# Experts of the first mixture: the product of gate and up kept in PSUM instead of an SBUF tile

## The diff under test

The multiply writes its product over the up half in PSUM, ScalarE and VectorE cut the two 16-bit halves from there, the SBUF tile for the product is gone, and the release of a PSUM half to the part after next is the low half's semaphore in place of the multiply's.

```diff
-        hid = sb("hid", [P, 2, n_col]) if gated else None
...
-        left = hid_done if gated else hid_lo_done
...
                     if gated:
-                        ins = nc.scalar.activation(to, hid[:, part % 2, :], ACT.Copy)
+                        ins = nc.scalar.activation(to, ps_u[:, part % 2, 0:n_col], ACT.Copy)
...
                     if gated:
-                        ins = nc.vector.tensor_tensor(lo, hid[:, part % 2, :], hi, ALU.subtract)
+                        ins = nc.vector.tensor_tensor(lo, ps_u[:, part % 2, 0:n_col], hi, ALU.subtract)
...
-                                nc.vector.tensor_tensor(hid[:, ch % 2, :], act_g[:, ch % 2, :], ps_u[:, ch % 2, 0:n_col],
+                                nc.vector.tensor_tensor(ps_u[:, ch % 2, 0:n_col], act_g[:, ch % 2, :], ps_u[:, ch % 2, 0:n_col],
                                                         ALU.mult).then_inc(hid_done, 1)
...
                     if CK * m + ch >= 2:
 
-                        pe.wait_ge(left, CK * m + ch - 1)
+                        pe.wait_ge(hid_lo_done, CK * m + ch - 1)
```

## The program it belongs to

```python
C = int(T * F_C / E)                       # 1024
topk_weight, topk_idx = jax.lax.top_k(scores, C)
xg = flat_x[topk_idx]
g = jnp.einsum('ecd,eid->eci', xg, Wg)
u = jnp.einsum('ecd,eid->eci', xg, Wu)
h = jax.nn.gelu(g, approximate=False) * u
eo = jnp.einsum('eci,edi->ecd', h, Wd)
eo = eo * topk_weight[..., None]
flat_out = jnp.zeros_like(flat_x).at[topk_idx.reshape(-1)].add(eo.reshape(-1, d))
```

## Baseline

| | us |
|---|---|
| median of 3 runs | 2178.97 |
| profiled execution | 2168.92 |
| its span | 2167.2 |
| TensorE matmul busy | 1694.7 (78%) |
| VectorE busy | 1338.6 (62%) |
| ScalarE busy | 1164.8 (54%) |
| GpSimd busy | 1233.5 (57%) |

### Its profile

How to read it: one execution, slowest core, us unless ns; L and a number is a source line. 1 busy time by engine, 2 the same in 40 slices (tenths; PEclk the granted TensorE clock), 3 DMA queues, 4 the chain that set the end, 5 groups by cost and what they waited for, 6 DMA issues and landing times. The chain is left out here.

```text
span 2167.2 us, 71206 instructions
## 1 busy us (share of the span) xinstructions
PE 1694.7 (78%) x29612; PEld 1115.0 (51%) x29614; DVE 1338.6 (62%) x2811; ACT 1164.8 (54%) x1660; POOL 1233.5 (57%) x1113
## 2 busy tenths in 40 slices
PE   4888888999859938778777528889988999999244
PEld 2555555666647725455544314545555566665133
DVE  2677765677637677866665426787774455554553
ACT  2677767777734415544444315656665666665032
POOL 4455543666535617888888745767775345452134
PEclk9999999999969959998888858999998999999567
DMA  5444444555421123434443345333333354443132
GB/s 167 142 139 143 141 135 119 154 153 155 147 62 26 43 61 77 81 56 70 72 71 58 34 106 141 123 107 111 123 116 113 103 147 137 133 145 103 41 76 37
DMA packets 225509, 225.69 MB, mean 104 GB/s; under 512 B 62336, under 2 KB 171696, under 8 KB 225200
## 3 DMA queue, kind: packets, MB, share of 16 engines
q1 hardware_dynamic: 199856, 201.62, 31.3%
q0 software_dynamic: 25344, 19.62, 6.8%
HBM read 143.12 MB, written 78.42 MB: 102 GB/s over the span
## 5 line engine op out<-in xcount | busy, mean ns | idle before, releaser
L478 ACT ACTIVATE A_probs<-A_ps_ring 128x1024 f32<-128x1024 f32 (+1 forms) x512 | 524.9, 1025 | 321.2 <-PE A_ps_ring L829 318.0
L605 DVE TENSOR_REDUCE A_row_max<-A_ps_ring 128x8 bf16<-128x1024 f32 (+1 forms) x512 | 516.0, 1008 | 240.8 <-PE A_ps_ring L745 236.8
L847 PE MATMUL A_ps_o<-A_probs,A_v_ones 128*32 128x128 f32 x8192 | 341.3, 286 | 13.6 <-POOL A_probs L465 11.3
L1468 POOL DMA_INDIRECT M_experts_rows<-table,M_experts_index x144 | 169.3, 1176 | 141.4 <-DMA M_experts_index<-list 98.7
L1482 POOL DMA_INDIRECT acc<-M_experts_res,M_experts_index x128 | 216.2, 1689 | 45.0 <-issue 41.9
L847 PEld LDWEIGHTS A_ps_o<-A_probs,A_v_ones 128*32 128x32 f32 x8192 | 198.4, 111 | 71.3 <-POOL A_probs L465 13.4
L760 PE MATMUL A_ps_ring<-A_q_parts,A_k_parts 32*128 32x128 f16 x4096 | 210.1, 221 | 0.5 <-DVE A_max_rows L595 0.5
L745 PE MATMUL A_ps_ring<-A_k_parts,A_q_parts 32*128 32x128 f16 (+1 forms) x4096 | 189.2, 211 | 26.4 <-ACT A_probs L478 19.0
L829 PE MATMUL A_ps_ring<-A_max_rows,sel 32*128 32x128 bf16 x4096 | 204.5, 218 | 0.0
L745 PEld LDWEIGHTS A_ps_ring<-A_k_parts,A_q_parts 32*128 32x128 f16 x4096 | 111.6, 95 | 152.4 <-issue 123.5
L1552 ACT ACTIVATE M_experts_act_g<-M_experts_ps_g 128x512 f32<-128x512 f32 x128 | 75.9, 594 | 190.8 <-PE M_experts_ps_u L1730 190.8
(11 more groups left out here) (231 smaller groups left out, 3972.7 us busy)
## 6 DMA issues: line engine op xcount, KB each, us to landing
A_q_parts<-parts_q SPq DMA_DIRECT2D x128, 256.0 KB
parts_q<-A_q_both SPq DMA_DIRECT2D x64, 256.0 KB, 2.2
A_k_parts<-parts_k SPq DMA_DIRECT2D x64, 256.0 KB, 3.1
numerators<-A_raw SPq DMA_DIRECT2D x64, 256.0 KB
A_outT<-numerators SPq DMA_DIRECT2D x64, 256.0 KB, 3.3
A_outT<-reciprocals SPq DMA_DIRECT2D x64, 256.0 KB, 3.3
A_k_parts<-parts_k SPq DMA_DIRECT2D x64, 154.0 KB, 2.8
parts_k<-A_k_both SPq DMA_DIRECT2D x32, 256.0 KB, 3.2
```

Of the source, the lines that this page charges most:

```text
L478: nc.scalar.activation(probs[0:nk, n % 4, :], ring[0:nk, (2 * s) % 3].rearrange("p j n -> p (j n)"), ACT.Exp, scale=scale).then_inc(exp_do ...
L605: nc.vector.tensor_reduce(row_max[:, b % 2, 2 * half:2 * half + 2, 0:4], ring[:, (2 * s + 1) % 3, :, 0:4 * nk].rearrange("p j (g k) -> p j ...
L847: ins = mm(ps_o[32 * g:32 * g + VW, j * P:(j + 1) * P], v_ones[:, q % 3, r, 4 * j + g, :], probs[:, n % 4, (4 * jj + g) * P:(4 * jj + g + ...
L1468: nc.gpsimd.indirect_dma_start(out=rows[:, q, t, :], out_offset=None, in_=table, in_offset=bass.IndirectOffsetOnAxis(ap=index[:, e, at:at ...
```

## A guess before measuring

The prediction took GpSimd's gathers and scatters, 13.3 us a unit, as the bound hiding the longer TensorE loop; 2179 us plus 7 (about 5 at the start, 2 for hiccups) gave 2186 us, range 2175 to 2207.

## Timing with the edit

New time over old: 1.0037, so close to no change.

The changed kernel takes 2184.78 us (median of 22 runs) against 2178.54 us for the kernel before: a ratio of 1.0037 with an interval of 1.0021 to 1.0053, so some 8 us slower by the ratio (0.0037 x 2178.5); the medians lie 6.2 us apart. The profiled execution has a span of 2179.0 us. In the changed kernel, and in those built from it, a line of the code stands two numbers lower than in the kernel before (L1480 is there L1482).

What follows compares the result with a forecast made beforehand.

Steps and rivals of the forecast that it cites:

- What bounds the stage: Expert stage: GpSimd, issuing every gather and scatter-add, sets the pace at 13.3 us per unit of 512 tokens.
- The new spacing: TensorE's parts: waiting for the low half lengthens the spacing from 1.97 to about 3.45 us, 12.5 to 13 a unit.
- The start: Before GpSimd's first scatter: the first result comes some seven hand-overs later than the first affected one, about 5 us later.
- hiccups: Early in the expert stage: 2 us added for while TensorE's lead is still small.
- the loop of 14 us a unit: Expert stage: low clock or ScalarE's long copies make the new loop overtake GpSimd, 32 x 0.7 = 22 us.
- the multiply's own time: VectorE's multiply, which already reads PSUM: expected to stay near 0.69 us with its product in PSUM.
- The sum: Whole kernel: 2179 + 7 = 2186 us; chances: faster 0.05, same 0.55, slower 0.40.
- The slower side: Whole kernel: 2203 us if the new loop takes 14 us a unit; slower as an outcome had chance 0.40.

## Looking back

### Why the prediction held, and the steps of it that missed

The main cause of the loss is the later release of the PSUM pair in the first units. A unit is 512 tokens, worked on in four parts; each part ends with VectorE's multiply of gate and up and with the cut of the product into a high and a low 16-bit half. With the product in PSUM, the part after next may start only when VectorE has cut the low half, and not when it has multiplied. Put alone into the kernel before, with the product still in SBUF, this wait took it from 2174.1 to 2187.6 us (ratio 1.0070, 1.0043 to 1.0096); in the first 4 of the 32 units alone it took it to 2182.8 us (1.0037), and in the other 28 alone to 2174.5 us (1.0008, no difference).

- **What bounds the stage.** I said that GpSimd's gathers and scatters do, at 13.3 us a unit, so that a longer loop on TensorE is hidden. Right: with the late release from the fifth unit on alone, TensorE waited 94.3 us for low halves and the time stayed (2174.5 us beside 2174.1).
- **The new spacing.** I said that two parts follow each other after 3.45 us in place of 1.97, and that the loop takes 12.5 to 13 us a unit. Right: a hand-over at the upper level of the clock took 3.48 us, and over the stage a unit took 12.9 us. It was close to GpSimd, as said: the last scatter started 24.3 us after the last result before, and 11.5 after.
- **The start.** I said that the first scatter comes 5 us later, as nothing hides the wait there, and added 2 us for hiccups. Right in kind, but the term was mis-sized: the first scatter came 9.5 us later in the changed kernel (48.4 us after the first gather in place of 38.9), 6.0 with the late release alone and 6.8 with it in the first four units. My 5 us do not follow from my own spacing: seven hand-overs, each longer by 3.45 - 1.97 = 1.48 us, make 10.4 us. In the traces the seven took 29.4 us in place of 18.3, which is 11.1 more, and the scatter then followed 2.0 us sooner behind them. The spacing was not the one I had read, though. Before, the seven took 2.6 us each in the mean and not 1.97. After, they took 4.2 and not 3.45, and part of that is the clock: from 835 to 847 us TensorE was granted the lower level in the changed kernel (0.50 of full speed) and the upper one before (1.00). Two hand-overs took 4.85 and 3.36 us at the lower level, where one at the upper level took 3.48 us in the same kernel and 1.73 us at the same place with the late release alone; so I estimate that the clock made 3.0 us of the 9.5 in these two (4.85 + 3.36 - 3.48 - 1.73). The last of the seven took 4.84 us at the upper level, 1.4 more than 3.48, as ScalarE's long copies stood ahead of its Gelu: I had named them only for the loop of 14 us a unit. TensorE fell back from the upper level inside these seven hand-overs in all three kernels that have the late release in the first units, where it stood still some 2 us ahead of a part, and in none of the other five. That this standing still is why it fell is not shown.
- **The step that was left out.** I looked at the place of the product only for the multiply's own time ("I expect it to stay near 0.69 us"; it took 0.693) and took GpSimd's pace, 13.3 us a unit, as given. But the place makes GpSimd faster. In two kernels in which only the up matmuls wait for the low half, the one with the product in PSUM took 2165.8 us and the one with it in SBUF 2173.9; GpSimd's gathers and scatters took 375.7 us in place of 383.6. With the late release everywhere they took 370.0 us with PSUM (the changed kernel) and 379.1 with SBUF. The cut of the low half read two SBUF tiles before and reads one now. Two scatters, each started some 0.2 us after such a cut of 0.68 us, show what that does: 1.91 us beside two SBUF inputs and 1.55 beside one. The Trainium skill gives the reason in "SBUF — State Buffer", section "SBUF: two separate sides": VectorE and GpSimd share a port pair under an exclusive lock, which a VectorE instruction with two SBUF inputs takes against a GpSimd instruction that reads SBUF. The two scatters agree with it: 0.47 us of the first cut were left when its scatter started, and the scatter took 0.36 us more than the other. The lock itself is in no trace.
- **The sum.** I said 2186 us, 7 more than before, with a chance of 0.55 on "same" and 0.40 on "slower"; it was 2184.8, and 1.0037. That the total is so near is in part luck, because two sizes were missed in opposite ways: the start cost 9.5 us and not 5 or 7, and the faster GpSimd, which I didn't have, paid some of it back. How much it paid in the changed kernel itself is less sharp: first to last scatter fell by 4.7 us against the late release alone (413.8 to 409.1), but the first scatter came 3.5 us later than there, and the ratios of the two, 1.0070 and 1.0037, have intervals that overlap. The full 8 us show only where GpSimd sets the pace; in the changed kernel GpSimd waited 28.6 us for results, 14.4 of them for the first, so TensorE's loop took part of it.
- **The slower side.** I gave 2203 us if the loop were to take 14 us a unit (2179 + 22 is 2201; the sum is 2 us off). It didn't take 14: over the stage it was 12.9, and the granted clock between first and last scatter was 0.97, above the 0.88 before.

That the late release is no necessary part of keeping the product in PSUM shows in the kernel that keeps it there and holds back only the three up matmuls for the low half, while gate's start as before: the first scatter came 40.9 us after the first gather in place of 48.4, and the kernel took 2167.6 us beside 2174.1 before (ratio 0.9961, 0.9940 to 0.9981).

### What to carry to other kernels

When a result is kept in the buffer it was made from, ask at once what now waits for that buffer, and price the wait where nothing hides it: the first units before the slow engine has a backlog, not the steady state. Give each buffer its own release: here gate's had nothing to do with the low half, and its matmuls never had to wait for it. And when GpSimd issues the transfers that bound a stage, count VectorE's instructions beside it that read two SBUF tiles: moving one input of one of them to PSUM was worth 8 us between the two kernels whose up matmuls alone wait, although VectorE was never the bottleneck itself. It was worth nothing certain where TensorE's wait had grown by the same step.

### What the runs showed of the hardware that was not expected

- A GpSimd scatter that starts some 0.2 us after the start of a VectorE subtraction of two SBUF tiles of 128x512 took 1.91 us, and 1.55 us where one of the two lay in PSUM; the subtraction itself took 0.68 us in both.
- Between the first and the last scatter, many short waits of TensorE went with a higher granted clock than fewer long ones: 0.97 of full speed in the changed kernel, whose 87 waits for the low half after 840 us sum to 104.8 us and are 2.5 us at the longest, and 0.88 in the kernel before, whose 20 waits for gathered rows sum to 76.8 us and reach 8.5 us. In the late-release kernel with SBUF it was 0.96 with 87 such waits.
- Ahead of the first scatter it was the other way round: 0.72 in the changed kernel, with waits of 2.01 and 2.10 us at hand-overs, and 0.82 before. The length of a wait alone does not tell the clock.
